# Norm 1 applied in the transposed layout, on an input that the host lays out transposed, with the fill reordered

## What was changed

The host also gives x transposed (`xt`, features on the partitions). In the steady part the row means, which VectorE computes on the partitions, are stored to DRAM element by element and read back as one row broadcast to all partitions; VectorE subtracts that row from `xt`. In the fill (batches 0 to 3) two matmuls with a matrix of 1/F give the means instead. The ReLU is taken of the centred input. The factor rstd, which is positive, is applied later: to the self product when ScalarE evicts it, and to the adjacency's rows by GpSimd ahead of its split into parts. y1 and its transposes are gone. In the fill, the neighbour product comes ahead of the self product, the sum and statistics of batches 0 and 1 move into the iteration before, and the rounding of weights is reordered.

```diff
                     m = shifted(i, 4)
 
-                    wait_count(sp, s_x1, m, 1, -1)
-                    pass_waits(sp, s_passed)
-                    sp.dma_start(x_sb[m[1] % 2][:, :, :], batch_of(x, m)).then_inc(s_x[m[1] % 2], 16)
+                    wait_count(sp, s_h1t_lo, m, 1, -1)
+                    pass_waits(sp, s_passed)
+                    sp.dma_start(xt_sb[m[1] % 2][:, :, :], batch_of(xt, m)).then_inc(s_xt[m[1] % 2], 16)
                     if at_start(m, 0):
                         load_first_layer()
                     wait_count(sp, s_at_lo, m, 1, -1)
                     pass_waits(sp, s_passed)
                     sp.dma_start(adjt_sb[m[1] % 2][:, :, :], batch_of(adjt, m)).then_inc(s_adjt[m[1] % 2], 16)
+                    wait_count(sp, s_x1, m, 1, -1)
+                    pass_waits(sp, s_passed)
+                    sp.dma_start(x_sb[m[1] % 2][:, :, :], batch_of(x, m)).then_inc(s_x[m[1] % 2], 16)
...
-                    for j in range(G):
-                        stack(m, j)
+                    stack(m, 0)
+                if there(i, 4) and not filling(i):
+                    m = shifted(i, 4)
+
+                    wait_count(sp, s_mv1, m, 1, 1)
+                    pass_waits(sp, s_passed)
+                    if not filling(shifted(i, -1)):
+                        wait_dma(sp, s_mean_wide, shifted(m, -5))
+                        pass_waits(sp, s_passed)
+                    sp.dma_start(mean_dram.rearrange("t q -> q t"), mv1[:, :, 0],
+                                 allow_slow_non_contiguous=True).then_inc(s_mean_out[m[1] % 2], 16)
+                if there(i, 1):
+                    stack(shifted(i, 1), 1)
+                if there(i, 4) and not filling(i):
+                    m = shifted(i, 4)
+
+                    wait_dma(sp, s_mean_out, shifted(m, -4))
+                    pass_waits(sp, s_passed)
+                    wait_count(sp, s_centred, m, 1, 0)
+                    pass_waits(sp, s_passed)
+                    sp.dma_start(mean_wide[:, :], mean_dram.rearrange("t q -> (t q)").unsqueeze(0).to_broadcast([P, N]))\
+                      .then_inc(s_mean_wide[m[1] % 2], 16)
+                if there(i, 1):
+                    for j in (2, 3):
+                        stack(shifted(i, 1), j)
...
-                    if g == 6 and there(i, 4):
-                        m = shifted(i, 4)
-
-                        wait_count(pe, s_y1, m, 1, 1)
-                        bank_read(pe, (s_h2t_lo, shifted(m, -2)),
-                                      (s_h1t_lo, shifted(m, -1)))
-                        transposed(ps_front[2], y1).then_inc(s_y1t, 1)
-                        if at_start(m, 0):
-                            warm(WARM_PRODUCT)
-                        if at_start(m, 1):
-                            warm(WARM_SECOND)
+                    if g == 6 and at_start(i, -4):
+                        warm(WARM_PRODUCT)
+                    if g == 6 and at_start(i, -3):
+                        warm(WARM_SECOND)
...
+                    if g == 4 and there(i, 4) and filling(i):
+                        m = shifted(i, 4)
+
+                        wait_dma(pe, s_xt, m)
+                        if at_start(m, 0):
+                            pe.wait_ge(s_consts, 3)
+                        bank_read(pe, (s_h2t_lo, shifted(m, -2)), (s_centred, shifted(m, -1)))
+                        for c in range(T):
+                            last = mm(ps_front[2][:, 0, :], mean_of_rows[:, :], xt_sb[m[1] % 2][:, c, :],
+                                      start=(c == 0), stop=(c == T - 1))
+                        last.then_inc(s_row_mean, 1)
...
-                        nc.scalar.activation(self_part[:, :, :], ps_front[0][:, :, :], copy)\
-                          .then_inc(s_self_copied, 1)
-                        if at_start(m, 0):
-                            act.wait_ge(s_w_qk, 16 * 4)
-                            rounded_weights(WQ, WV)
+                        wait_count(act, s_rstd1, m, 1, 1)
+                        for t in range(T):
+                            last = nc.scalar.activation(self_part[:, t, :], ps_front[0][:, t, :], ACT.Identity,
+                                                        scale=rstd1[:, t:t + 1])
+                        last.then_inc(s_self_copied, 1)
...
+                    if g == 7 and there(i, 4) and not filling(i):
+                        m = shifted(i, 4)
+
+                        wait_count(act, s_centred, m, 1, 1)
+                        wait_count(act, s_nbr_in, m, 1, 0)
+                        wait_count(act, s_self, m, 1, 0)
+                        nc.scalar.activation(h1t[0][:, :, :], xt_sb[m[1] % 2][:, :, :], ACT.Relu)\
                           .then_inc(s_h1t_hi, 1)
...
-                v.scalar_tensor_tensor(h1t[1][:, :, :], ps_front[2][:, :, :], 0.0, f32(h1t[0][:, :, :]),
+                v.scalar_tensor_tensor(h1t[1][:, :, :], xt_sb[m[1] % 2][:, :, :], 0.0, f32(h1t[0][:, :, :]),
                                        ALU.max, ALU.subtract).then_inc(s_h1t_lo, 1)
...
-                    if g == 5 and there(i, 4):
-                        m = shifted(i, 4)
-
-                        wait_count(dve, s_rstd1, m, 1, 1)
-                        wait_count(dve, s_y1t, m, 1, 0)
-                        normalised(y1, x_sb[m[1] % 2], mv1, rstd1).then_inc(s_y1, 1)
...
+                    if g == 5 and early(shifted(i, 3)):
+                        m = shifted(i, 3)
+
+                        wait_count(dve, s_l0_sum, m, 1, 1)
+                        wait_count(dve, s_x1_biased, m, 1, -1)
+                        v.scalar_tensor_tensor(x1[m[1] % 2][:, :, :], l0_sum[:, :, :], 0.0, x_sb[m[1] % 2][:, :, :],
+                                               ALU.max, ALU.add).then_inc(s_x1, 1)
...
+                    if g == 6 and there(i, 4) and not filling(i):
+                        m = shifted(i, 4)
+
+                        wait_dma(dve, s_xt, m)
+                        wait_dma(dve, s_mean_wide, shifted(m, -4))
+                        v.tensor_tensor(xt_sb[m[1] % 2][:, :, :], xt_sb[m[1] % 2][:, :, :],
+                                        mean_wide[:, :].unsqueeze(1).to_broadcast([P, T, N]), ALU.subtract)\
+                         .then_inc(s_centred, 1)
...
+                    if g == 5 and there(i, 4):
+                        m = shifted(i, 4)
+
+                        wait_dma(pool, s_adjt, m)
+                        wait_count(pool, s_rstd1, m, 1, 1)
+                        pass_waits(pool, s_passed)
+                        for t in range(T):
+                            last = gp.tensor_scalar(adjt_sb[m[1] % 2][:, t, :], adjt_sb[m[1] % 2][:, t, :],
+                                                    rstd1[:, t:t + 1], 0.0, ALU.mult, ALU.add)
+                        last.then_inc(s_at_scaled, 1)
...
+        "xt": np.ascontiguousarray(x.reshape(B, P, T, T, P).transpose(0, 4, 3, 2, 1)).reshape(B, P, T, N),
...
```

More of the change, by code:

```diff
@@ L81, in batch_of, with build @@
     return dram[i[0] * 2 + i[1]]
-def build(nc, x, adjq, adjt, w0, wq, wk, wv, wo, bq, bk, bv, bo, out):
+def build(nc, x, xt, adjq, adjt, w0, wq, wk, wv, wo, bq, bk, bv, bo, out):
     B = x.shape[0]
@@ L111, in build @@
         ident = sb("ident", [P, P])
+        mean_of_rows = sb("mean_of_rows", [P, P])
         minus_half = sb("minus_half", [P, T])
@@ L121, in build @@
         rstd1, rstd2 = sb("rstd1", [P, T]), sb("rstd2", [P, T])
-        y1, y2 = sb("y1", [P, T, F]), sb("y2", [P, T, F])
+        y2 = sb("y2", [P, T, F])
+        xt_sb, mean_wide = [sb(f"xt_sb{p}", [P, T, N]) for p in range(2)], sb("mean_wide", [P, N])
+        mean_dram = nc.dram_tensor("mean_dram", (T, P), F32, kind="Internal").ap()
         at = (sb("at_hi", [P, T, N], F32R), sb("at_lo", [P, T, N], F32R))
@@ L175, in build @@
         s_stats1, s_mv1, s_var1 = sem("s_stats1"), sem("s_mv1"), sem("s_var1")
-        s_rstd1, s_y1 = sem("s_rstd1"), sem("s_y1")
+        s_rstd1, s_centred = sem("s_rstd1"), sem("s_centred")
+        s_row_mean = sem("s_row_mean")
+        s_xt, s_mean_out, s_mean_wide = sems("s_xt"), sems("s_mean_out"), sems("s_mean_wide")
+        s_at_scaled = sem("s_at_scaled")
         s_at_hi, s_at_lo = sem("s_at_hi"), sem("s_at_lo")
-        s_y1t, s_h1t_hi, s_h1t_lo = sem("s_y1t"), sem("s_h1t_hi"), sem("s_h1t_lo")
+        s_h1t_hi, s_h1t_lo = sem("s_h1t_hi"), sem("s_h1t_lo")
         s_nbr_in, s_nbr_in_hi, s_nbr_in_lo = sem("s_nbr_in"), sem("s_nbr_in_hi"), sem("s_nbr_in_lo")
@@ L202, in at_start, with filling, early @@
             return isinstance(i[0], int) and i[1] == c
+        def filling(i):
+            return isinstance(i[0], int) and i[1] < 0
+        def early(m):
+            return isinstance(m[0], int) and 0 <= m[1] < 2
         def head_there(i, g):
@@ L401, in iteration @@
                         wait_count(pe, s_h2t_lo, m, 1, 1)
-                        bank_read(pe, (s_h1t_lo, shifted(m, 2)), (s_h2t_lo, m))
```

(134 more changed lines are left out.)

13 lines of the change are left out of this document (3 added, 10 removed).

## The program it belongs to

```python
h = jnp.maximum(_layernorm(x, axis=-1), 0.0)
agg = einsum('bij,bjf->bif', adj, h) / maximum(sum(adj, -1), 1e-6)
x = x + relu(einsum('bnf,of->bno', concatenate([h, agg], 2), W))
h = jnp.maximum(_layernorm(x, axis=-1), 0.0)
q, k, v = (h @ Wq.T + bq, ...)              # 8 heads of 32
scores = einsum('bhqd,bhkd->bhqk', q, k) * 32 ** -0.5 * (adj + adj)
x = x + einsum('bhqk,bhkd->bhqd', softmax(scores), v) @ Wo.T + bo
```

## The kernel as it stood

| | before |
|---|---|
| median time | 633.24 us |
| profiled execution: time, span | 632.49 us, 630.4 us |
| busy over the span: PE, DVE, ACT, POOL | 605.4, 536.5, 534.0, 457.6 us |
| busy from 100 to 300 us: PE, DVE, ACT, POOL | 200.00, 180.89, 180.64, 155.85 us |
| first matmul on ctxt_hi in two iterations that follow each other | 299.81 and 317.73 us |
| transpose of y, 128x128 f32, mean of one | 273 ns |
| POOL TENSOR_SCALAR on probs, 128x256 f32, mean of one | 488 ns |
| DVE normalisation of x_sb, 128x256 f32, median of one (two a batch) | 414 ns |
| stack transfer from issue to landing, median | 2.4 us |

### Its profile

How to read it: one execution, slowest core, us unless ns; L and a number is a source line. 1 busy time by engine, 2 the same in 40 slices (tenths; PEclk the granted TensorE clock), 3 DMA queues, 4 the chain that set the end, 5 groups by cost and what they waited for, 6 DMA issues and landing times.

```text
span 630.4 us, 21351 instructions
## 1 busy us (share of the span) xinstructions
PE 605.4 (96%) x5554; PEld 563.7 (89%) x5554; DVE 536.5 (85%) x2149; ACT 534.0 (85%) x1606; POOL 457.6 (73%) x1000
## 2 busy tenths in 40 slices
PE   7688999999999999999999999999999999999986
PEld 6587899999999999999999999999999999998764
DVE  4778899898998888899888899998889899897762
ACT  3237999888989898898989888998988898988994
POOL 3336887877777787777778777777787877776672
PEclk8989999999999999999999999999999999999989
DMA  5146566666665565666555665655566665544550
GB/s 200 68 98 179 143 175 154 174 153 154 177 155 148 152 167 150 166 167 157 151 150 158 157 175 150 165 150 151 152 169 161 152 166 155 152 120 124 135 118 35
DMA packets 50997, 94.30 MB, mean 150 GB/s; under 512 B 9233, under 2 KB 9234, under 8 KB 50962
## 3 DMA queue, kind: packets, MB, share of 16 engines
q1 hardware_dynamic: 50962, 93.89, 57.2%
HBM read 26.74 MB, written 8.39 MB: 56 GB/s over the span
## 4 chain that ended last, share of the span: by engine, by line
PE 87%; DVE 4%; ACT 4%; issue 2%; SPq 1%; DMA 1%; POOL 1%; POOLq 0%; DVEq 0%; ACTq 0%
PE ps_front L304 48%; PE ps_t L313 17%; PE ps_s L331 9%; PE ps_ctx L353 9%; PE ps_front L313 4%; ACT probs L491 2%; SPq L238 1%; DVE y L611 1%; DVE stats L595 0%; DMA adjq_sb<-adjq 0%; POOL probs L804 0%; DMA mask<-adjq_sb 0%; DVE ctxt_lo L743 0%; DVE masked L624 0%; DVE nbr_in_lo L717 0%
## 5 line engine op out<-in xcount | busy, mean ns | idle before, releaser
L804 POOL TENSOR_SCALAR probs<-probs,inv_sum 128x256 f32<-128x256 f32 x512 | 243.3, 488 | 34.6 <-DVE inv_sum L634 34.3
L491 ACT ACTIVATE probs<-masked,neg_max 128x256 f32<-128x256 f32 x512 | 258.1, 516 | 4.6 <-POOL neg_max L795 4.2
L624 DVE CUSTOM_DVE_ANT_0 masked<-ps_s,mask 128x256 f32<-128x256 f32 x512 | 194.5, 418 | 34.9 <-PE ps_s L331 31.2
L313 PE MATMUL ps_t<-ident,probs 128*128 128x128 f32 x1024 | 134.9, 274 | 1.9 <-ACT attn_t_last L506 1.0
L313 PEld LDWEIGHTS ps_t<-ident,probs 128*128 128x128 f32 x1024 | 116.3, 141 | 3.3 <-POOL probs L804 2.4
L331 PE MATMUL ps_s<-kq_stack 96*128 96x256 f32 x512 | 114.8, 306 | 2.6 <-DMA kq_stack<-kq 1.9
L795 POOL TENSOR_SCALAR neg_max<-row_max 128x2 f32<-128x2 f32 x256 | 56.1, 223 | 74.5 <-DVE row_max L624 42.1
L491 ACT ACTIVATION_READ_ACCUMULATOR probs<-masked,neg_max 128x1 f32 x512 | 105.6, 206 | 0.0
L506 ACT ACTIVATE attn_t_first<-ps_t 128x512 f32<-128x512 f32 x128 | 75.8, 592 | 33.6 <-PE ps_t L313 33.6
L331 PEld LDWEIGHTS ps_s<-kq_stack 96*128 96x128 f32 x512 | 78.4, 191 | 4.6 <-DVE row_max L624 3.3
L506 ACT ACTIVATE attn_t_last<-ps_t 128x512 f32<-128x512 f32 x128 | 78.3, 613 | 0.5 <-PE ps_t L313 0.5
(11 more groups left out here) (78 smaller groups left out, 1564.1 us busy)
## 6 DMA issues: line engine op xcount, KB each, us to landing
kq_stack<-kq SPq DMA_DIRECT2D x384, 128.0 KB, 2.4
x_sb<-x SPq DMA_DIRECT2D x32, 256.0 KB, 2.7
adjt_sb<-adjt SPq DMA_DIRECT2D x32, 256.0 KB, 2.8
adjq_sb<-adjq SPq DMA_DIRECT2D x32, 256.0 KB, 2.7
mask<-adjq_sb SPq DMA_DIRECT2D x32, 256.0 KB, 2.3
out<-out_sb SPq DMA_DIRECT2D x32, 256.0 KB, 2.7
w_raw<-w SPq DMA_DIRECT2D x2, 256.0 KB, 3.5
w_raw<-wq SPq DMA_DIRECT2D x1, 256.0 KB, 4.8
```

What stands on the lines that cost most here:

```text
L313: last = nc.tensor.transpose(dst[:, f, t * P:t * P + P], src[:, t, f * P:f * P + P], ident[:, :])
L491: last = nc.scalar.activation(probs[p][:, t, :], masked[p][:, t, :], ACT.Exp, bias=neg_max[:, p, t:t + 1], scale=SCALE2, accum_out=row_sum ...
L624: last = v.tensor_tensor_reduce(out=masked[p][:, t, :], in0=ps_s[g % 2][:, t, :], in1=mask[m][:, t, :], scale=1.0, scalar=LOWEST, op0=ALU. ...
L804: last = gp.tensor_scalar(probs[p][:, t, :], probs[p][:, t, :], inv_sum[:, p, t:t + 1], 0.0, ALU.mult, ALU.add)
```

## Expected

The prediction took TensorE to bound the steady state and the fill to be a chain of waits. From 633 us it took 10 us for transposes and 4 us for the fill: 619 us, range 606 to 635.

## Timing with the edit

The edit cost 39.3% of the run time.

The kernel takes 880.88 us after the change (879.32 to 885.4, four runs) against 633.62 us before it in the same runs: the ratio is 1.393, with a 95% interval of 1.385 to 1.400. The profiled execution's span is 877.5 us.

A forecast was written before the change was run, and what follows sets the result against it.

The forecast's parts named there:

- A small-element store could take 2 us longer than 2.4 us; then TensorE waits 0.8 us a batch, 646 us.: Row-mean store on the stack transfers' queue: later stacks and input, net 13 us more, 646 us; slower by over 1%: 0.13.
- The forecast of 619 us: Whole kernel: 633 us less 10 us of TensorE transposes and 4 us of fill; faster by over 1%: 0.70.
- the less likely side: Whole kernel slower by over 1%, through late row-mean transfers: 646 us, chance 0.13.
- 28 x 0.35 us of TensorE are saved, 10 us.: Steady state: four transposes of the normalised input go, 0.35 us a batch, without a matmul in exchange in 28 batches.
- the forecast's sum: Whole kernel: 633 - 10 - 4 = 619 us, from the transposes removed and the shorter fill.
- The iteration of 17.9 us: Steady state: the prediction's time for one iteration (one batch), with TensorE busy throughout.
- GpSimd and ScalarE have idle time in the steady state.: Steady state: idle time takes GpSimd's adjacency scaling, about 1 us a batch, and ScalarE's eviction split in two.
- VectorE trades two normalisations for one subtraction, about even.: VectorE's work: two normalisations go and one subtraction comes, with about no net change.
- The fill gets about 4 us shorter.: Fill: no wait for the factor, normalising or transposes, and an earlier sum of batches 0 and 1; 4 us in all.

## Afterwards

### Why the prediction was wrong

**The main cause.** The changed kernel takes 880.9 us instead of 633.6 because it stores the 256 row means of each batch as single 4-byte elements side by side in DRAM. The in-order queue could issue the broadcast read only 8.1 to 11.7 us after that store, and six stack transfers stood behind it. VectorE stood idle for 244.9 us in 28 batches, about the whole loss of 247 us. With only the form of the store changed to one row of 1 KB (a row of x, not the means), in the same place and with the same waits, the kernel took 651.5 us and VectorE waited 16.5 us: 229 of the 247 us were the form of the store. With the means from matmuls and no transfer at all it took 643.9 us.

**"A small-element store could take 2 us longer than 2.4 us; then TensorE waits 0.8 us a batch, 646 us."** This is the step that failed. The forecast of 619 us put the two transfers at nothing, because at 2.4 us each they just fit between the statistics and the remainder. The mechanism was named, as the less likely side, and its term was mis-sized: the store took 6 to 9 us longer, and a batch cost 27.0 us in place of 18.2 (the starts of the subtraction, 69.6 to 799.6 us over 27 intervals, against those of the old normalisation, 60.2 to 552.1 us). The sum took its 2.4 us from stack transfers, whose rows are 2 KB; nothing in the trace of before stored single elements to DRAM. The row was a price for another form of transfer, and the range should have been open on that side. The price also left out TensorE's clock, which fell to 0.85 on the mean from 100 to 300 us while TensorE waited.

The Trainium skill, "DMA: Bandwidth & Descriptors", section "Rules for kernel authors", says that a strided last dimension lowers to one descriptor per element; the packet counts agree, 28 x 256 more small packets. The same page, "Anatomy of one DMA — SWDGE (gpsimd) path", describes transfers that GpSimd issues (SyncE issued these). It says that the semaphore's update waits until the last byte is confirmed in the target memory, and that this weighs most for HBM, which is the DRAM here. The trace fits that, with all packets begun within about 1.5 us and the queue's wait ended 8.1 us or more behind the issue. Its "Specifications" say that below 512 B a transfer does read-modify-write. That alone can't be the price: the same 4-byte elements 512 bytes apart in DRAM landed after 1.6 us.

**"28 x 0.35 us of TensorE are saved, 10 us."** The transposes are gone, but the time isn't, because TensorE then no longer sets the pace. With the means left out, so that no transfer and no matmul stood for them, the kernel took 654.3 us, ratio 1.034 (1.031 to 1.037), where the forecast's sum gives 618 (from the 631.4 us of the kernel before in the same runs, with 3 us for the fill); TensorE was busy for 194.8 of 200 us. Where mean products of 0.68 us took the place of the transposes of 0.35 us, TensorE was busy for all of the 200 us and the account by TensorE's time came out: an iteration took 18.69 us against 18.27, and 28 x 0.42 us is about the 12 us measured. The iteration of 17.9 us that the prediction names is a misreading: it starts from 299.81 us, but the first matmul on ctxt_hi of that iteration starts at 299.46 us. No term of the sum used it.

**"GpSimd and ScalarE have idle time in the steady state."** This step failed too, and by how much stays in part open. Idle time on an engine with a fixed order doesn't have to lie where the work is put. The new scaling (0.94 us a batch) and the adjacency's split stand ahead of the negated maxima in GpSimd's program, and with the means left out ScalarE waited 47.3 us for those maxima from 100 to 580 us; in the kernel before it waited 4.2 us in the whole execution. But the scaling and the order alone don't make the loss: the kernel with the means from matmuls has the same ones, took 643.9 us with more work on TensorE, and lost no time of TensorE to the 24.3 us that ScalarE waited there.

**"VectorE trades two normalisations for one subtraction, about even."** Busy time in the changed kernel is even (538.9 against 536.5 us). But the remainder of h1t now reads both inputs from SBUF, where one came from PSUM: its median is 681 ns before, 793 ns after, and 1,130 ns with the means left out, where GpSimd's at_hi also rose from 622 to 1,016 ns. The Trainium skill, "SBUF — State Buffer", section "Who interferes with whom", says that a VectorE instruction with two SBUF inputs contends with a GpSimd instruction that reads SBUF. The runs agree: the subtraction took 682 to 689 ns in every batch with the means in PSUM, beside GpSimd's split, and up to 1,806 ns with them in SBUF, where it began after GpSimd's split had begun. How the 23 us that the means-free kernel takes above the one before divide among the scaling, this contention and the split eviction on ScalarE stays open.

**"The fill gets about 4 us shorter."** Nearly right at the end of the fill, and less in the time: the statistics of the fifth batch end 2.9 us earlier (at 55.3 us, before at 58.2 us). The first product on ctxt_hi started at 79.4 us with the means from matmuls and at 78.8 us with the means left out, against 80.2 us before, so 0.8 to 1.4 us were left once the pipeline was full.

### What to carry to other kernels

Price a transfer by a row of its own form: target memory, element size and spacing. If the trace has none, treat a scattered store to DRAM on a cycle through all engines as unknown, and keep it off that cycle: compute the values in the layout that needs them (a matmul did it here for 0.68 us of TensorE), or leave space between the elements: 512 bytes apart they gave 657.9 us in place of 880.9, in a run that broadcast another row. What it costs to read spaced elements back, no run shows. When the full engine gets less to do, ask what the next engine's fixed order does with the work that it is given in exchange, and test the sum with that cost left out.

### What the runs showed of the hardware that was not expected

- The same 256 elements of 4 bytes held the queue for 8.1 to 11.7 us side by side in DRAM, and landed after 1.6 us 512 bytes apart in DRAM and after 2.5 us in a row of SBUF; 128 elements of 8 bytes side by side in DRAM took 3.3 us.
- A slow store delays its neighbours: the median stack transfer took 4.4 us from issue to landing in the changed kernel, 2.4 us before and 2.6 us with the one-row store.
- VectorE's subtraction of two SBUF tiles took 691 to 694 ns in the changed kernel, where no GpSimd operation ran beside it, and 1,515 ns on the mean with the elements stored into SBUF. There it began after GpSimd's at_lo in 26 of 28 batches and took 902 to 1,806 ns. With the elements 512 bytes apart it began first in 17 batches and took 689 to 779 ns, and at_lo then took 1,602 to 1,821 ns in place of 1,294. So of the two, the one that begins second takes longer, and a shorter wait for a transfer can move an operation into this. With one operand in PSUM (the means from matmuls) the subtraction took 682 to 689 ns in all 28 batches, beside GpSimd's at_hi or at_lo. One batch with the elements in SBUF, one with them 512 bytes apart, and the subtraction from PSUM (ns min/median/max, first and last start):

```profile
258.53 1.29 POOL L958 TENSOR_TENSOR at_lo<-adjt_sb,at_hi 128x512 fp32r<-128x512 f32 x1
258.57 1.80 DVE L856 TENSOR_TENSOR xt_sb<-xt_sb,mean_wide 128x512 f32<-128x512 f32 x1 [0.83 <-DMA mean_wide<-x]
```

```profile
312.00 0.69 DVE L856 TENSOR_TENSOR xt_sb<-xt_sb,mean_wide 128x512 f32<-128x512 f32 x1 [0.63 <-DMA mean_wide<-x]
312.05 1.80 POOL L958 TENSOR_TENSOR at_lo<-adjt_sb,at_hi 128x512 fp32r<-128x512 f32 x1
```

```profile
L841 DVE TENSOR_TENSOR xt_sb<-xt_sb,ps_front x28: 682/687/689, 62.1 to 565.4; 128x512 f32<-128x512 f32 x28
```
